# Sandwich layer on eight cores: LN2 tile by tile, a first sum without its shift, twelve ternary buffers at the end

### What is the reference?

```python
def _layernorm(x, axis=-1, eps=1e-5):
    m = jnp.mean(x, axis=axis, keepdims=True)
    v = jnp.var(x, axis=axis, keepdims=True)
    return (x - m) / jnp.sqrt(v + eps)
...
# x (4, 2048, 2048); Wq, Wk, Wv, Wo (2048, 2048); 16 heads
scores = jnp.einsum('bthd,bshd->bhts', q, k) * mask
attn = jax.nn.softmax(scores / T ** 0.5, axis=-1)
...
# W_up, W_gate (8192, 2048), W_down (2048, 8192)
def ternary_quant(w):
    scale = jnp.mean(jnp.abs(w)) + EPS
    q = jnp.clip(jnp.round(w / scale), -1.0, 1.0) * scale
    return w + jax.lax.stop_gradient(q - w)
...
x = x + _layernorm(attn(_layernorm(x)))        # out @ Wo inside
x = x + _layernorm(ffn(_layernorm(x)))         # (silu(x up) * (x gate)) down
```

### Which lines change?

LN1's shift is no longer added to x on ScalarE: x1 is kept without it (LN2 removes any shift of a row anyway), `ln_nm[0]` now holds mean times inverse deviation, and the last sum subtracts it together with the final layernorm's own shift. VectorE takes LN1, the sum and LN2 of a tile in one iteration. The signs of chunk 0 move into the first half of the output projection, those of chunk 1 and its loads ahead of the FFN. TensorE makes chunk 0 in spans of 512, 384 and 128 tokens, with the last tile's transposition inside the second. In the fourth block of the down projection twelve ternary buffers take the place of four, eight of them in the space of hidden chunks that have been read; the last twelve groups are done tile by tile, from twelve buffers of their own. x1 is reloaded by GpSimd's queue after the last weights, into seven buffers (the eighth tile into the first one, after its store). The last sums are three per tile, and a half is stored as soon as it is summed.

```diff
-    LASTG, LASTQ = 3, 8
+    LASTG, LASTQ = 3, 12
...
-    tdl = [at(arena_d_h, f"tdl{i}", (128, TQ), BF16, delta=2 * i * TQ) for i in range(LASTQ)]
+
+    tdq = tdn + [at(arena_a_h, f"tdq{i}", (128, TQ), BF16, delta=2 * i * TQ) for i in range(8)]
+    tdl = [at(arena_a_h, f"tdl{i}", (128, TQ), BF16, delta=2 * (8 + i) * TQ) for i in range(LASTQ)]
+
+    x1f = [at(arena_a_h, f"x1f{i}", (128, D), F32, delta=2 * (20 + 4 * i) * TQ) for i in range(3)] + \
+          [at(arena_d_h, f"x1f{i}", (128, D), F32, delta=8 * (i - 3) * TQ) for i in (3, 4)] + \
+          [at(arena_a_h, f"x1f{i}", (128, D), F32, delta=8 * (6 - i) * TQ) for i in (5, 6)]
+    x1f = x1f + [x1f[0]]
+
+    x1f_free = [12, 14, 16, 18, 20, 20, 20]
...
-        return db, gr, tdn[n % 4]
+        return db, gr, tdq[gr % 12] if db == 3 else tdn[n % 4]
...
+    def down_free(n):
+
+        db, gr = divmod(n, NGR)
+        if db < 3 or gr < 4:
+            return down_read(n - 4)
+        if gr >= NGR - LASTQ:
+            return dmg, 3 * (NGR - LASTG) + (8 + gr - (NGR - LASTQ)) // 2 + 1
+        if gr >= 12:
+            return down_read(n - 12)
+        return dmg, 3 * (NGR - LASTG) + (gr - 4) // 2 + 1
...
-                qk = (n - 3 * NGR - 4) // 2
-                if 0 <= qk < QT:
-
-                    sy.wait_ge(dmg, 3 * (NGR - LASTG) + 2 * qk + 2)
-                    sy.dma_start(out=x1f[qk][:, 0:hD],
-                                 in_=x1_spill[qk * 128:(qk + 1) * 128, 0:hD]).then_inc(f_x[qk], 16)
-                    sy.dma_start(out=x1f[qk][:, hD:D],
-                                 in_=x1_spill[qk * 128:(qk + 1) * 128, hD:D]).then_inc(f_x[qk], 16)
...
+            def ld_x1(qk):
+                for half in (0, 1):
+                    g.dma_start(out=x1f[qk][:, half * hD:(half + 1) * hD],
+                                in_=x1_spill[qk * 128:(qk + 1) * 128, half * hD:(half + 1) * hD]).then_inc(f_x[qk], 16)
...
+            for qk in range(QT - 1):
+                g.wait_ge(dmg, 3 * (NGR - LASTG) + x1f_free[qk])
+                ld_x1(qk)
...
+                if qk == 1:
+                    g.wait_ge(f_s0, 16)
+                    g.wait_ge(f_t0, 16)
+                    ld_x1(QT - 1)
...
-            add_signs(0)
...
+                if u == 8:
+                    add_signs(0)
...
+            for qk in range(QT):
+                wo_st(qk, 1)
+                v.wait_ge(a_st, 2 * QT + 2 * qk + 2)
+                v.bn_aggr(lnm[0][:, 2 * qk:2 * qk + 2], ast[:, qk * 24:qk * 24 + 24]).then_inc(a_mv, 1)
+                if qk >= 2:
+                    copy_h2(0, qk - 2, b_ev[0])
+
+
+                v.wait_ge(a_rs, qk + 1)
+                v.wait_ge(a_mv, qk + 1)
+                v.tensor_tensor(lnn[0][:, qk:qk + 1], lnm[0][:, 2 * qk:2 * qk + 1], lnr[0][:, qk:qk + 1],
+                                ALU.mult).then_inc(a_nm, 1)
+                v.wait_ge(x2_x[qk % 4], 16 * (qk // 4 + 1))
+                v.wait_ge(x2_y[qk % 4], 16 * (qk // 4 + 1))
+                xb = x2[qk % 4]
...
-                if qk < QT:
...
-                    v.wait_ge(a_rs, qk + 1)
-                    v.wait_ge(a_mv, qk + 1)
-                    v.tensor_scalar(lnn[0][:, qk:qk + 1], lnm[0][:, 2 * qk:2 * qk + 1], -1.0, lnr[0][:, qk:qk + 1],
-                                    ALU.mult, ALU.mult).then_inc(a_nm, 1)
...
-                                    ALU.mult, ALU.mult).then_inc(b_nm, 1)
-                if qk >= 2:
-                    copy_h2(qk - 2)
...
-                                           xb[:, 0:hD], ALU.mult, ALU.add)
-                    v.scalar_tensor_tensor(xb[:, hD:D], R01[:, b0 * 512:b0 * 512 + hD], lnr[0][:, qk:qk + 1],
-                                           xb[:, hD:D], ALU.mult, ALU.add).then_inc(a_x1, 1)
-            copy_h2(QT - 1)
+                v.scalar_tensor_tensor(xb[:, hD:D], R01[:, b0 * 512:b0 * 512 + hD], lnr[0][:, qk:qk + 1],
+                                       xb[:, hD:D], ALU.mult, ALU.add)
+                v.scalar_tensor_tensor(xb[:, 0:hD], attn_half[:, qk * hD:(qk + 1) * hD], lnr[0][:, qk:qk + 1],
+                                       xb[:, 0:hD], ALU.mult, ALU.add).then_inc(a_x1, 1)
+                v.wait_ge(a_x1, qk + 1)
+                for c in range(4):
+                    b = v.bn_stats(bst[:, qk * 24 + c * 6:qk * 24 + c * 6 + 6], xb[:, c * 512:(c + 1) * 512])
+                b.then_inc(b_st, 1)
+                v.wait_ge(b_st, qk + 1)
+                v.bn_aggr(lnm[1][:, 2 * qk:2 * qk + 2], bst[:, qk * 24:qk * 24 + 24]).then_inc(b_mv, 1)
+                if qk + 1 < QT:
+                    wo_st(qk + 1, 0)
+                v.wait_ge(b_rs, qk + 1)
+                v.wait_ge(b_mv, qk + 1)
+                v.tensor_scalar(lnn[1][:, qk:qk + 1], lnm[1][:, 2 * qk:2 * qk + 1], -1.0, lnr[1][:, qk:qk + 1],
+                                ALU.mult, ALU.mult).then_inc(b_nm, 1)
+            copy_h2(0, QT - 2, b_ev[0])
+
+            copy_h2(0, QT - 1, b_ev[0])
+            copy_h2(1, QT - 1, b_ev[1])
+            add_signs(1)
 
 
...
-            for qk in range(QT):
+            def value_f(qk):
+
                 v.wait_ge(f_rs, qk + 1)
                 v.wait_ge(f_mv, qk + 1)
-                v.tensor_scalar(lnn[2][:, qk:qk + 1], lnm[2][:, 2 * qk:2 * qk + 1], -1.0, lnr[2][:, qk:qk + 1],
-                                ALU.mult, ALU.mult).then_inc(f_nm, 1)
+                v.scalar_tensor_tensor(lnn[2][:, qk:qk + 1], lnm[2][:, 2 * qk:2 * qk + 1], lnr[2][:, qk:qk + 1],
+                                       lnn[0][:, qk:qk + 1], ALU.mult, ALU.add).then_inc(f_va, 1)
+
+            v.wait_ge(a_nm, QT)
+            st_f(0)
+            value_f(0)
+            for qk in range(QT):
                 if qk + 1 < QT:
                     st_f(qk + 1)
+                    value_f(qk + 1)
+                da = down_out[:, qk * 1536:(qk + 1) * 1536]
+                v.wait_ge(f_va, qk + 1)
                 v.wait_ge(f_x[qk], 32)
-                v.wait_ge(f_xn, qk + 1)
-                v.tensor_add(x1f[qk][:, 0:1536], x1f[qk][:, 0:1536], down_out[:, qk * 1536:(qk + 1) * 1536])
-                v.tensor_add(x1f[qk][:, 1536:D], x1f[qk][:, 1536:D], bankD[qk]).then_inc(f_ad, 1)
+                v.wait_ge(f_xn, 2 * qk + 1)
+                v.scalar_tensor_tensor(x1f[qk][:, 0:hD], da[:, 0:hD], lnn[2][:, qk:qk + 1], x1f[qk][:, 0:hD],
+                                       ALU.subtract, ALU.add).then_inc(f_ad, 1)
+                v.wait_ge(f_xn, 2 * qk + 2)
+                v.scalar_tensor_tensor(x1f[qk][:, hD:1536], da[:, hD:1536], lnn[2][:, qk:qk + 1], x1f[qk][:, hD:1536],
+                                       ALU.subtract, ALU.add)
+                v.scalar_tensor_tensor(x1f[qk][:, 1536:D], bankD[qk], lnn[2][:, qk:qk + 1], x1f[qk][:, 1536:D],
+                                       ALU.subtract, ALU.add).then_inc(f_ad, 1)
 
         @blk.scalar
         def _(s):
...
-            s.wait_ge(sv, 28)
-            signs(0)
+                if u == 8:
+                    s.wait_ge(sv, 28)
+                    signs(0)
...
-                    s.activation(x2[qk % 4], x2[qk % 4], AF.Identity, bias=lnn[0][:, qk:qk + 1]).then_inc(a_xp, 1)
...
+            for qk in range(QT):
+                rs(qk, a_mv, a_ln, a_rs, 0, epsb[:, 0:1])
                 if qk >= 2:
                     copy_h2(qk - 2)
-            copy_h2(QT - 1)
+                rs(qk, b_mv, b_ln, b_rs, 1, epsb[:, 0:1])
+                s.wait_ge(b_nm, qk + 1)
+                s.wait_ge(b_rs, qk + 1)
+                if qk >= 2:
+                    s.wait_ge(b_tr, 2 * (qk - 1))
+                s.activation(xn2[qk % 2], x2[qk % 4], AF.Identity, bias=lnn[1][:, qk:qk + 1],
+                             scale=lnr[1][:, qk:qk + 1]).then_inc(b_xn, 1)
+            copy_h2(QT - 2)
+            signs(1)
...
-                elif 4 <= n < 4 * NGR - LASTQ:
-                    s.wait_ge(*down_read(n - 4))
-                if n >= 4 * NGR - LASTQ:
-
-                    chunk = 32 + n - (4 * NGR - LASTQ)
-                    s.wait_ge(dmg, 3 * (NGR - LASTG) + chunk // 2 + 1)
+                elif n >= 4:
+                    s.wait_ge(*down_free(n))
...
-                s.wait_ge(f_nm, qk + 1)
+                if qk + 1 < QT:
+                    rs(qk + 1, f_mv, f_ln, f_rs, 2, epsd[:, 0:1])
                 s.wait_ge(f_rs, qk + 1)
                 da = down_out[:, qk * 1536:(qk + 1) * 1536]
-                s.activation(da, da, AF.Identity, bias=lnn[2][:, qk:qk + 1], scale=lnr[2][:, qk:qk + 1])
-                s.activation(bankD[qk], bankD[qk], AF.Identity, bias=lnn[2][:, qk:qk + 1],
-                             scale=lnr[2][:, qk:qk + 1]).then_inc(f_xn, 1)
-                if qk + 1 < QT:
-                    rs(qk + 1, f_mv, f_ln, f_rs, 2, epsd[:, 0:1])
+                s.activation(da[:, 0:hD], da[:, 0:hD], AF.Identity, scale=lnr[2][:, qk:qk + 1]).then_inc(f_xn, 1)
+                s.activation(da[:, hD:1536], da[:, hD:1536], AF.Identity, scale=lnr[2][:, qk:qk + 1])
```

(180 more changed lines are left out.)

### Where does the old version spend its time?

The page is one execution under the profiler, slowest core; times in us unless marked ns, Lnnn a source line. Parts: engine busy times, 40 slices in busy tenths (PEclk is TensorE's granted clock), DMA queues, the critical chain, the costliest instruction groups (busy, mean ns, idle before and its releaser), DMA issues.

```text
span 2370.0 us, 35199 instructions; the slowest of 8 cores (2355.5 to 2370.0 us)
## 1 busy us (share of the span) xinstructions
PE 2216.2 (94%) x12536; PEld 1156.8 (49%) x12536; DVE 1047.0 (44%) x1555; ACT 1319.4 (56%) x1517; POOL 163.3 (7%) x312
## 2 busy tenths in 40 slices
PE   3999999999999898699999999999999999999974
PEld 2446657766776544344444444444444444444432
DVE  4544455555555426545444444444443213132324
ACT  4322444444444515576677667667666666666473
POOL 1110000000000000000000000000000000000000
PEclk9999999999999999899999999999999999999987
DMA  8789877887886753577767677777664445444663
GB/s 233 158 174 291 226 229 239 249 220 235 240 248 214 143 143 125 186 235 254 238 224 250 238 240 239 242 247 237 226 229 143 143 151 156 151 155 152 188 221 142
DMA packets 109739, 488.97 MB, mean 206 GB/s; under 512 B 12232, under 2 KB 12248, under 8 KB 83968
## 3 DMA queue, kind: packets, MB, share of 16 engines
q1 hardware_dynamic: 65664, 339.77, 44.0%
q0 software_dynamic: 43904, 146.95, 23.5%
HBM read 503.45 MB, written 16.78 MB: 220 GB/s over the span
## 4 chain that ended last, share of the span: by engine, by line
PE 88%; ACT 3%; DVE 3%; issue 3%; DMA 3%; ACTq 0%; DVEq 0%; SPq 0%; POOL 0%; POOLq 0%
PE R L1264 37%; PE R L1271 17%; PE R L1059 13%; PE R L1094 9%; PE R L1193 4%; PE R L1149 3%; PE R L1135 3%; DMA x1t<-xs 1%; DMA fs<-DownR 1%; ACT strip L926 1%; DVE bst L766 1%; DVE stats L545 1%; PE R L1104 0%; PE R L1156 0%; PE R L1114 0%
## 5 line engine op out<-in xcount | busy, mean ns | idle before, releaser
L1264 PE MATMUL R<-h_T,tt 128*128 128x512 bf16 x4032 | 870.7, 379 | 1.9 <-DVE tt L744 1.9
L1264 PEld LDWEIGHTS R<-h_T,tt 128*128 128x128 bf16 x4032 | 394.3, 98 | 477.4 <-issue 2.4
L926 ACT ACTIVATE strip<-R 128x512 bf16<-128x512 f32 (+3 forms) x384 | 178.2, 490 | 320.4 <-DVE R L634 254.2
L1059 PE MATMUL R<-arena_a,wqk 128*128 128x512 bf16 x1280 | 299.0, 382 | 13.8 <-ACT arena_a L900 13.8
L1094 PE MATMUL R<-wvg,arena_a 128*128 128x256 bf16 x2048 | 242.0, 273 | 0.0
L946 ACT ACTIVATE tt<-fs,s_up 128x1024 bf16<-128x1024 f32 x126 | 143.8, 1141 | 139.3 <-PE R L1264 139.3
L1094 PEld LDWEIGHTS R<-wvg,arena_a 128*128 128x128 bf16 x2048 | 199.2, 98 | 27.6
L1059 PEld LDWEIGHTS R<-arena_a,wqk 128*128 128x128 bf16 x1280 | 124.7, 98 | 146.4 <-issue 18.2
L744 DVE TENSOR_TENSOR tt<-tt,G_b 128x1024 bf16<-128x1024 bf16 x126 | 87.2, 692 | 174.9 <-ACT G_b L949 174.9
L1149 PE MATMUL R<-Vb,strip 128*128 128x129 bf16 x1152 | 126.3, 222 | 30.8 <-ACT strip L926 30.3
L744 DVE TENSOR_TENSOR tt<-tt,strip 128x1024 bf16<-128x1024 bf16 x126 | 87.2, 692 | 147.3 <-ACT strip L949 147.3
(11 more groups left out here) (193 smaller groups left out, 2471.7 us busy)
## 6 DMA issues: line engine op xcount, KB each, us to landing
arena_x<-DownR SPq DMA_DIRECT2D x64, 1024.0 KB, 8.1
fs<-UpL SPq DMA_DIRECT2D x126, 512.0 KB, 5.6
fs<-GateL POOLq DMA_DIRECT2D x126, 512.0 KB, 6.7
arena_x<-UpL SPq DMA_DIRECT2D x32, 1024.0 KB, 8.2
arena_x<-GateL SPq DMA_DIRECT2D x32, 1024.0 KB, 7.3
abx<-UpL SPq DMA_DIRECT2D x32, 1024.0 KB, 6.7
abx<-GateL SPq DMA_DIRECT2D x32, 1024.0 KB, 9.1
fs<-DownR SPq DMA_DIRECT2D x64, 512.0 KB, 4.2
```

The lines of the kernel that those rows point to most:

```text
L926: s.activation(pst[e % 4][:, 0:nt * 128], bank[e % 3][:, 0:nt * 128], AF.Exp).then_inc(sx, 1)
L1059: ins = t.matmul(bank_of(n), wsl[:, (dc % 8) * 128:(dc % 8 + 1) * 128], h_Tv[:, dc, tb * 512:(tb + 1) * 512], start=(dc == 0), stop=(dc == ...
L1264: ins = t.matmul(reg[:, th * 512:(th + 1) * 512], w_t[:, dc * 128:(dc + 1) * 128], h2_Tv[:, dc, th * 512:(th + 1) * 512], start=(dc == 0), ...
```

### How long did it take before?

| What | Value |
|---|---|
| median time | 2368.21 us (2366.74 the lowest) |
| profiled execution: its own time, span of the slowest core | 2371.53 us, 2370.0 us |
| spans of the eight cores | 2355.5 to 2370.0 us |
| TensorE busy | 2216.2 us (94%) |
| VectorE, ScalarE, GpSimd busy | 1047.0, 1319.4, 163.3 us |
| chain that ended last | TensorE 88%, ScalarE 3%, VectorE 3%, DMA 3%, issue 3% |
| 920 to 1004 us: TensorE busy, granted clock | 58.44 of 84 us, 0.88 |
| 2340 to 2370 us: TensorE busy | 0 |
| reload of half a tile of x1 (512 KB), store of half a tile | 7.2 us, 2.8 to 3.8 us from issue to landing |

### Did it help?

The edit saved 1.6% of the run time.

The kernel is faster by 1.6%: the ratio to the kernel before is 0.9844, with a 95% interval of 0.9801 to 0.9886, that is 37 us (2329.0 and 2331.97 us against 2366.74 and 2368.21).

The account below looks back on a forecast made before the run. The prediction took TensorE, with gaps, to hold the end where the change acts. It subtracted 29 us for the second out-projection stage and 21 for the end: 2368.2 - 29 - 21 = 2318, named 2320 for leakage, range 2308 to 2336.

Parts of the forecast that it names:

- the end of the kernel: Down projection's ternary-weight wait and the last sums: about 21 us less in all.
- the out-projection stage: Second out-projection up to chunk 1 of the FFN, with the weight-sum wait before it: about 29 us less.
- the cost of a tile: Second out-projection loop: without ScalarE's shift pass, 8.1 us on TensorE and 8.4 on VectorE instead of 9.52.
- The 10 us forecast over the tiles: Loop over the second out-projection's tiles: cheaper tiles and the first tiles' waits together save about 10 us.
- The way from the last tile to chunk 1: From the last out-projection's end to chunk 1: some 25 us instead of 39.8, 15 us less.
- The wait for the weight sums: Ahead of the second out-projection: TensorE's 3.3 us wait goes.
- TensorE's idle time in the down projection: Near the end: 8.72 us waiting for ternary weights and some 2 us at low clock go; TensorE ends near 2328.5.
- The end after the last product: Last sum some 9 us after TensorE's last product, since twelve buffers give 5.2 us of products a tile; stores keep 11.5.
- The way to the other side: Strongest counter-case: x1's reload runs in series at 7.2 us a half tile, last store near 2400, time 2372.
- the first gain: The about 29 us forecast for the second out-projection stage, which a late reload of x1 would eat.

### Why was the prediction right about the end and wrong about the tiles?

The prediction added up 50 us, kept 48 of them and named 2320 us; 37 us came off. It was right in direction, and it put the kernel on the faster side of 2% slightly more often than not, where 1.6% was measured. What set the outcome: the end of the kernel gave 24 us of the 38 by which the mean core got shorter, the out-projection stage 13.5 in place of the 29 forecast. Of the 15 us missing there, 9 are a 2 us pass of ScalarE that took the place of the one removed in the loop over the tiles.

**The step that failed: the cost of a tile.** The prediction said that without ScalarE's shift pass "a tile costs about 8.1 us on TensorE and 8.4 us on VectorE", down from 9.52 us. That is each engine's own work, and this loop, which passes through the queues of both VectorE and ScalarE, did not run at it. Measured after the change, the step is 9.61 us. The 10 us forecast over the tiles were 3.0 on the mean core (130.7 to 127.7 us from the first output product to the end of the last out-projection). Before, the turn of the loop held the statistics of both layernorms, LN2's Ln and Exp, the shift pass (2.00 us) and the sums. After, it holds the sums, LN2's statistics, Ln and Exp, and then LN2's normalising pass (2.09 us), since the next tile's Ln, the first of ScalarE's two small steps to LN1's inverse deviation, stood behind that pass: its input was ready at 956.23, and it started at 957.46. With the normalising pass queued behind that Ln, and nothing else changed, the step fell to 8.49 us, close to the 8.4 forecast, and the stage by 9.0 us (160.0 to 151.0): this is the main cause of the missing gain, 9 of its 15 us. It brings the part over the tiles to 121.2 us, 9.5 less than before the change. With the shift pass put back into the new order the step was 11.96 us and the stage slower than before the change (178 to 181 us on six cores against 170), so the new order alone would have lost time; what removing the pass from the old order would have given was not tried.

The Trainium skill states in "TensorE: Matmul & The Clock Gate", in the section "Architectural detail: the array is 16× 32×32, not 1× 128×128", that the queues of ScalarE and VectorE are strictly first in, first out. The trace agrees: the Ln starts 1.2 us after its input is there, when the pass ahead of it ends, whose result it does not need.

**The way from the last tile to chunk 1.** Forecast 25 us, before 39.8, measured 32.3 (core 3). Two waits came that were put at 4 us together: 6.38 us for the seventh tile's normalised rows and 3.56 us for its copies. TensorE also lost clock after them: after the first wait sixteen products took 5.19 us at a granted clock of 0.70 on average, between its two levels of 1.2 and 2.4 GHz (969.1 to 974.3 us), against 3.5 us, half of the 7.07 that 32 take at 1.00. With the pass queued later, the first of these waits was still 7.4 us (core 6), the second 1.4, and the way 29.8 us on the mean core. So 5 of the 6 us that the reordering does not explain lie in this stretch; what would remove them was not tried, and their cause stays open. The trace shows one candidate: the copy that the second wait is for stands behind the last tile's normalising pass in ScalarE's queue, though the transposes that it copies had ended at 969.3 us. ScalarE's timeline of the changed kernel there, core 3:

```profile
974.69 2.09 ACT L1030 ACTIVATE xn<-x,ln_nm,ln_rs 128x2048 bf16<-128x2048 f32 x1 [0.59 <-DVE ln_nm L820]
976.69 1.00 ACT L1018 ACTIVATE h_T<-R 128x1024 bf16<-128x1024 bf16 x1
```

**The wait for the weight sums.** 3.3 us were to go and went: the mean core reaches its first output product 3.2 us earlier (831.8 to 828.6).

**TensorE's idle time in the down projection.** Forecast 10.5 us, measured 15.2 on the mean core: mis-sized, since only one wait, of 8.72 us, and the low clock behind it were counted. The core that was slowest before also waited 4.0 and 2.3 us for ternary weights earlier in the down projection, and other cores up to 7.3 us in all beside the one at the end. After the change all eight take 1312.9 to 1313.9 us from chunk 1 to the last product, against 1324.5 to 1334.7 before.

**The end after the last product.** Forecast 10.5 us, measured 9.1. The mechanism was right: with 24 products a tile (5.2 us) the chain of a tile nearly keeps up, and with eight groups in place of twelve the end took 32.9 us from the last product instead of 22.1, with nothing else slower. The forecast was 9 us to the last sum, and 9.5 were measured. The new last sums, three per tile, did not help: with the old sums, in the kernel before with the buffers, the reload and the twelve groups alone, the end took 21.7 us. With the new sums a tile's last sum comes every 5.4 us; a tile's chain took 5.04 before.

**The way to the other side,** a late reload of x1 in GpSimd's queue that was to eat the first gain, did not come. The half tiles took 12.2 us to land in the median, against 7.2 before, but they were issued early enough: VectorE's first sum of a tile waits for ScalarE's scaling, not for the reload.

The buffers, the reload and the twelve groups alone, in the kernel before, gave a ratio of 0.9874, 30 us, more than the 22.7 us of the mean core: the cores that had waited most for weights of the down projection were the slowest ones (core 2 waited 15.0 us in all and took 2370.0, core 3 waited 9.5 us and took 2355.5).

### What carries over to other kernels?

When a pass is taken out of a loop over several engines, write down the whole turn in the order of each queue, from a tile's first instruction to the next tile's first, and look for what stands in its place; the busy time of the engines is only a floor. A pass that the next turn does not wait for belongs behind the instructions that the next turn does wait for: moving one pass down gave 9 us here, a quarter of what the whole change had given. A small gap that comes once a tile need not be a missing buffer. The Trainium skill, in "Perfetto Trace Analysis", section "Optimization Strategy", names too little SBUF or PSUM as a possible reason for such a consistent bubble; here TensorE waited 1.5 to 2.0 us a tile for a PSUM bank, and a change of order took that wait away without any more banks.

### What did the runs show of the hardware?

A wait of TensorE can cost more than its length, and not always the same. In the changed kernel, after the wait of 6.38 us on core 3, the sixteen transposes ran at a granted clock of 0.50, the 1.2 GHz level (967.4 to 969.1 us), and took 1.86 us where they take 1.06. After 3.56 us on core 3 the next 32 products ran at 0.78 on average and took 7.90 us; after 3.38 us on core 5 the same products ran at 1.00, the 2.4 GHz level, and took 6.21 us, with the same program in the same execution. In the loop over the tiles on core 3, products behind waits of 1.46, 1.95 and 1.65 us ran at 1.00 and took 7.07 us; behind the 2.02 us ahead of the last out-projection they ran at 0.80 and took 8.75.
